# The low halves of split weights: 50 subtractions made by VectorE in place of GpSimd

## The edit

GpSimd's 50 `w_low` steps are taken out of its list. VectorE makes them, with the same operation and the same semaphores. For n = 1 each follows its `w_high`; those of n = 2 and 3 stand between VectorE's steps of L1 and L2, after ScalarE's `w_high` of the same chunk. ScalarE's list has the same steps with a few `w_high(2, i)` moved by one to three places against `l1_tanh`, `l1_squares` and `l1_rows`.

```diff
 # VectorE
+            def w_low(n, i):
+                hi, lo = split_parts(n, i)
+                dve.wait_ge(s_high[n], i + 1)
+                nc.vector.tensor_tensor(lo, loaded_chunk(n, i), hi, ALU.subtract).then_inc(s_split[n], 1)
...
             w_high(1, 0)
+            w_low(1, 0)
             l0_out(1)
             w_high(1, 1)
+            w_low(1, 1)
             w_high(1, 2)
+            w_low(1, 2)
             l1_rope(0, 0)
...
             l1_cd(0)
             l1_cs(1, 0)
+            w_low(2, 0)
+            w_low(2, 1)
             l1_x3T(0)
             l1_cs(1, 1)
             l1_cp(1, 0)
+            w_low(2, 2)
             l1_cp(1, 1)
+            w_low(2, 3)
             l1_gu(0, 0)
+            w_low(2, 4)
+            w_low(2, 5)
             l1_gu(0, 1)
...
             m_rows(2, 1, 0)
+            w_low(2, 14)
             m_xT(2, 1)
+            w_low(2, 15)
+            w_low(3, 0)
+            w_low(3, 1)
             m_s(2, 0, 0)
...
             m_h(2, 0, 0)
+            w_low(3, 5)
             m_h(2, 0, 1)
+            w_low(3, 6)
             m_h(2, 1, 0)
+            w_low(3, 7)
+            w_low(3, 8)
             m_w2(2, 0)
...
 # GpSimd
-            def w_low(n, i):
-                hi, lo = split_parts(n, i)
-                pool.wait_ge(s_high[n], i + 1)
-                nc.gpsimd.tensor_tensor(lo, loaded_chunk(n, i), hi, ALU.subtract).then_inc(s_split[n], 1)
...
             l0_rsqrt(1)
-            w_low(1, 0)
             l1_rsqrt(1, 0)
-            w_low(1, 1)
-            w_low(1, 2)
             l1_spread(0)
```

More of the change, by code:

```diff
@@ L1112, in _ @@
             l1_cs(1, 1)
+            l1_tanh(0, 0)
             w_high(2, 5)
             w_high(2, 6)
-            l1_tanh(0, 0)
+            w_high(2, 7)
             l1_cpT(1, 0)
             l1_cpT(1, 1)
-            w_high(2, 7)
+            l1_tanh(0, 1)
             w_high(2, 8)
             w_high(2, 9)
-            l1_tanh(0, 1)
             l1_cpv(1, 0)
             l1_cpv(1, 1)
+            l1_tanh(0, 2)
             w_high(2, 10)
             w_high(2, 11)
+            l1_squares(1, 2)
+            l1_rows(1, 2)
             w_high(2, 12)
-            l1_tanh(0, 2)
-            l1_squares(1, 2)
             w_high(2, 13)
-            l1_rows(1, 2)
-            w_high(2, 14)
-            w_high(2, 15)
             l1_tanh(1, 0)
             l1_tanh(1, 1)
+            w_high(2, 14)
             l1_tanh(1, 2)
+            w_high(2, 15)
             m_q(2, 0, 0)
@@ L1476, in _ @@
             w_high(1, 3)
+            w_low(1, 3)
             w_high(1, 4)
+            w_low(1, 4)
             w_high(1, 5)
+            w_low(1, 5)
             l1_s(0, 0)
@@ L1485, in _ @@
             w_high(1, 6)
+            w_low(1, 6)
             w_high(1, 7)
+            w_low(1, 7)
             l1_spread(1)
             w_high(1, 8)
+            w_low(1, 8)
             l1_dense(0)
             w_high(1, 9)
+            w_low(1, 9)
             l1_s(1, 0)
@@ L1494, in _ @@
             w_high(1, 10)
+            w_low(1, 10)
             l1_p(1, 1)
             w_high(1, 11)
+            w_low(1, 11)
             w_high(1, 12)
+            w_low(1, 12)
             l1_cs(0, 0)
@@ L1501, in _ @@
             w_high(1, 13)
+            w_low(1, 13)
             l1_dense(1)
@@ L1504, in _ @@
             w_high(1, 14)
+            w_low(1, 14)
             w_high(1, 15)
+            w_low(1, 15)
             w_high(1, 16)
+            w_low(1, 16)
             w_high(1, 17)
+            w_low(1, 17)
             l1_cd(0)
             l1_cs(1, 0)
+            w_low(2, 0)
+            w_low(2, 1)
             l1_x3T(0)
@@ L1512, in _ @@
             l1_cp(1, 0)
+            w_low(2, 2)
             l1_cp(1, 1)
+            w_low(2, 3)
             l1_gu(0, 0)
+            w_low(2, 4)
+            w_low(2, 5)
             l1_gu(0, 1)
+            w_low(2, 6)
+            w_low(2, 7)
             l1_cd(1)
             l1_gu(0, 2)
+            w_low(2, 8)
+            w_low(2, 9)
             l1_x3T(1)
+            w_low(2, 10)
             l1_down(0)
             m_rows(2, 0, 0)
+            w_low(2, 11)
             l1_gu(1, 0)
+            w_low(2, 12)
             l1_gu(1, 1)
+            w_low(2, 13)
             l1_gu(1, 2)
@@ L1533, in _ @@
             m_p(2, 1, 0)
+            w_low(3, 2)
             m_s(2, 1, 1)
@@ L1536, in _ @@
             m_p(2, 1, 1)
+            w_low(3, 3)
             m_at(2, 0, 1)
             m_at(2, 1, 0)
+            w_low(3, 4)
             m_wo(2, 0)
@@ L1551, in _ @@
             m_h(2, 1, 1)
+            w_low(3, 9)
+            w_low(3, 10)
             m_xT(3, 0)
+            w_low(3, 11)
+            w_low(3, 12)
             m_w2(2, 1)
             m_rows(3, 1, 0)
+            w_low(3, 13)
             m_xT(3, 1)
+            w_low(3, 14)
+            w_low(3, 15)
             m_s(3, 0, 0)
@@ L1652, in _ @@
             l0_rsqrt(1)
-            w_low(1, 0)
             l1_rsqrt(1, 0)
-            w_low(1, 1)
-            w_low(1, 2)
             l1_spread(0)
-            w_low(1, 3)
             l1_cspread(0, 0)
             l1_cspread(0, 1)
-            w_low(1, 4)
-            w_low(1, 5)
-            w_low(1, 6)
             l1_spread(1)
-            w_low(1, 7)
             l1_rsqrt(0, 1)
             l1_cspread(1, 0)
-            w_low(1, 8)
-            w_low(1, 9)
             l1_cspread(1, 1)
[L1671 to L1674, removed]
             l1_rsqrt(1, 1)
-            w_low(1, 14)
-            w_low(1, 15)
-            w_low(1, 16)
             l1_rsqrt(0, 2)
[L1680 to L1692, removed]
             l1_rsqrt(1, 2)
[L1694 to L1697, removed]
             m_rsqrt(2, 0, 0)
@@ L1700, in _ @@
             m_keys(0, 0)
-            w_low(3, 0)
             m_keys(0, 1)
@@ L1705, in _ @@
             m_values(0, 0)
-            w_low(3, 1)
             m_values(1, 0)
-            w_low(3, 2)
             m_rsqrt(2, 0, 1)
@@ L1712, in _ @@
             m_rsqrt(2, 1, 1)
[L1713 to L1718, removed]
             m_rsqrt(3, 0, 0)
-            w_low(3, 9)
-            w_low(3, 10)
-            w_low(3, 11)
             m_rsqrt(3, 1, 0)
[L1724 to L1727, removed]
             m_rsqrt(3, 0, 1)
```

## The program it belongs to

```python
x = L0(x, ctx)                    # softmax(x mem.T) mem, a gate, rmsnorm
# L1: self-attention, cross-attention, then two experts
mi = rms_norm(x, ln_post_attn_w)
v_out = silu(mi @ v_gate) * (mi @ v_up) @ v_down       # 256 -> 688 -> 256
l_out = silu(mi @ l_gate) * (mi @ l_up) @ l_down
x = x + where(vm, v_out, l_out)
# L2 and L3, each:
q = (layernorm(x) * g + b) @ Wq                        # 256 -> 16 heads x 64
k, v = split(ctx @ Wkv)
x = x + tanh(attn_gate) * (softmax(q k.T / 8, masked) v) @ Wo
x = x + tanh(ff_gate) * (gelu((layernorm(x) * g2 + b2) @ W1) @ W2)
```

## Where the time went without the edit

| what | value |
| --- | --- |
| time, median of 2 runs | 214.5 us (214.16 to 214.83) |
| profiled execution, its own time | 214.2 us |
| its span, slowest core | 212.4 us |
| spans of the 8 cores | 204.5 to 212.4 us |
| TensorE matmuls busy | 170.9 us (80%) |
| VectorE busy | 141.0 us (66%), 281 instructions |
| ScalarE busy | 114.8 us (54%) |
| GpSimd busy | 109.8 us (52%), 104 instructions |
| chain of waits, by engine | PE 40%, DVE 23%, ACT 15%, DMA 8%, POOL 6% |

### Its profile

The page is one execution under the profiler, slowest core; times in us unless marked ns, Lnnn a source line. Parts: engine busy times, 40 slices in busy tenths (PEclk is TensorE's granted clock), DMA queues, the critical chain, the costliest instruction groups (busy, mean ns, idle before and its releaser), DMA issues.

```text
span 212.4 us, 4593 instructions; the slowest of 8 cores (204.5 to 212.4 us)
## 1 busy us (share of the span) xinstructions
PE 170.9 (80%) x1772; PEld 131.7 (62%) x1772; DVE 141.0 (66%) x281; ACT 114.8 (54%) x342; POOL 109.8 (52%) x104
## 2 busy tenths in 40 slices
PE   0798979969797961999499974987669699889694
PEld 0677757644383431996296863875558498677594
DVE  0062488897987659546957499748773869856641
ACT  2245795187399984775210247664434536783440
POOL 9800377929794669678610273788652854001100
PEclk9999999988999998599999998899967979999999
DMA  5999995001999000000000497000000000000001
GB/s 81 302 345 320 344 350 207 0 0 40 290 281 372 14 0 0 3 0 3 0 3 2 151 321 319 5 3 2 0 0 3 0 3 0 3 0 3 0 3 49
DMA packets 4052, 20.30 MB, mean 96 GB/s; under 512 B 576, under 2 KB 1472, under 8 KB 2112
## 3 DMA queue, kind: packets, MB, share of 16 engines
q1 hardware_dynamic: 4032, 20.02, 28.6%
HBM read 19.75 MB, written 0.26 MB: 94 GB/s over the span
## 4 chain that ended last, share of the span: by engine, by line
PE 40%; DVE 23%; ACT 15%; DMA 8%; POOL 6%; issue 5%; SPq 2%; POOLq 0%; ACTq 0%; DVEq 0%
PE bank_D L363 9%; PE bank_C L363 9%; DMA wB<-in_w 8%; PE bank_A L363 7%; PE bank_B L363 7%; ACT e L918 5%; ACT wA L848 3%; POOL wA L1620 2%; DVE e L1334 2%; POOL stats L1584 2%; SPq L332 2%; DVE pT L1398 2%; ACT km L848 2%; DVE y L1411 2%; DVE k L1371 1%
## 5 line engine op out<-in xcount | busy, mean ns | idle before, releaser
L1620 POOL TENSOR_TENSOR wA<-wA 128x512 f16<-128x512 f32 x34 | 41.6, 1236 | 15.1 <-DVE wA L1394 9.7
L1584 POOL TENSOR_TENSOR stats<-stats,neghalf 128x1 f32<-128x1 f32 x16 | 9.1, 567 | 43.1 <-DVE stats L1204 42.4
L1620 POOL TENSOR_TENSOR wB<-wB 128x512 f16<-128x512 f32 x16 | 19.3, 1236 | 3.3 <-ACT wB L848 3.3
L1394 DVE CAST wA<-wA 128x512 f16<-128x512 f32 x18 | 13.2, 763 | 2.8 <-POOL wA L1620 2.8
L848 ACT ACTIVATE wA<-wA 128x512 f16<-128x512 f32 x16 | 9.8, 631 | 8.7 <-POOL wA L1620 5.6
L1334 DVE TENSOR_TENSOR e<-e,mx 128x512 f32<-128x512 f32 x16 | 13.9, 867 | 0.6
L1589 POOL TENSOR_SCALAR stats<-stats 128x1 f32<-128x1 f32 x8 | 2.4, 302 | 19.7 <-ACT pT L864 19.7
L848 ACT ACTIVATE wB<-wB 128x512 f16<-128x512 f32 x16 | 9.8, 632 | 3.6 <-POOL wB L1620 3.6
L363 PE MATMUL bank_A<-k,wA 128*128 128x128 f16 x96 | 8.1, 266 | 4.2 <-DVE k L1371 4.2
L1630 POOL TENSOR_TENSOR km<-wA,cst 128x1024 f32<-128x1024 f32 x4 | 7.8, 1944 | 6.3 <-PE bank_B L633 3.9
L363 PEld LDWEIGHTS bank_A<-k,wA 128*128 128x128 f16 x96 | 7.8, 124 | 4.4 <-issue 4.4
(11 more groups left out here) (314 smaller groups left out, 503.0 us busy)
## 6 DMA issues: line engine op xcount, KB each, us to landing
wA<-in_w SPq DMA_DIRECT2D x7, 1024.0 KB, 14.8
wB<-in_w SPq DMA_DIRECT2D x6, 1024.0 KB, 12.4
wA<-in_w SPq DMA_DIRECT2D x2, 1536.0 KB, 20.3
wA<-in_w SPq DMA_DIRECT2D x1, 768.0 KB, 15.5
w<-in_w_gate SPq DMA_DIRECT2D x1, 512.0 KB, 7.1
par<-in_params SPq DMA_DIRECT2D x1, 269.0 KB, 7.3
xT<-in_x_T SPq DMA_DIRECT2D x1, 256.0 KB, 5.3
x<-in_x_rows SPq DMA_DIRECT2D x1, 256.0 KB, 7.5
```

Source lines behind the costliest of these rows:

```text
L1394: nc.vector.tensor_copy(split_parts(n, i)[0], loaded_chunk(n, i)).then_inc(s_high[n], 1)
L1584: nc.gpsimd.tensor_tensor(stats[g][:, 9:10], stats[g][:, 8:9], neghalf[:], ALU.pow).then_inc(sems["r"], 1)
L1620: nc.gpsimd.tensor_tensor(lo, loaded_chunk(n, i), hi, ALU.subtract).then_inc(s_split[n], 1)
```

## Measured

New time over old: 1.045, so slower.

The changed kernel takes 222.45 us (median of 11 runs, 220.13 to 223.32), the kernel before 213.88 us in the same comparison (10 runs, 211.02 to 214.86). The ratio is 1.045, with a 95% interval of 1.0395 to 1.0506: slower by 4.5%, outside the predicted range.

The account below looks back on a forecast made before the run. VectorE and transfers were to bound 26 to 77 us, TensorE's matmuls, interrupted by VectorE's operand preparation, most of the chain from 90 us. 214.5 - 12 + 5 = 207.5 us, range 202 to 215 us.

Parts of the forecast that it names:

- VectorE's sum: VectorE's busy time over the whole kernel: 141 us plus 34.5 us of subtractions minus 18 us, so 157 us.
- About 12 us: Saving on the chain, as casts, low halves and row normalisations shorten without GpSimd subtractions beside them: about 12 us.
- counted with 1.7 us: Part of the saving: the weight-chunk cast on the chain was to fall from 2.14 to 0.42 us.
- About 4 us: Cost of some eight new subtractions directly ahead of VectorE operations on the chain, 0.35 to 0.7 us each.
- another 1 us: Cost before 60 us, where VectorE's slack is thin: 12.4 us more in, some 9 us back.
- The rival that was named: GpSimd's remaining products limit the saving to 4 us, VectorE's queue and later operands lose 8 us: 218.5 us; no separate chance.

## Afterwards

### Why the prediction was wrong

**The outcome and its main cause.** 207.5 us was forecast, with a range of 202 to 215 us, and 222.45 us measured, against 213.88 us before. The main cause is a wait of ScalarE. It casts the 16 weight chunks of layer L2 (n = 2) to f16, in place, and may cast chunk i only when the low half of chunk i - 2 is made. Once VectorE makes that half, in its order behind softmax and expert steps, ScalarE stands before its casts for 19.5 us (3.6 us before), with exponentials, tanh steps and copies behind them that VectorE and TensorE need in turn. With the same 50 subtractions on VectorE in the same places, and only this wait loosened by splitting each chunk of L2 into a place six chunks before it, ScalarE did not wait for them at all and the kernel took 215.42 us. Its ratio to the kernel before is 1.0019 (0.9956 to 1.0082), where the changed kernel's is 1.045. The same loosening of the kernel before gave 213.55 us, a ratio of 1.0024, so it is worth nothing by itself. By the median of the eight cores 7.1 us of a loss of 9.7 us are this wait, and 2.6 us are left.

**VectorE's sum came out, by two errors that nearly cancel.** Forecast were 34.5 us added, 18 us back because GpSimd's subtractions no longer stretch VectorE's operations, and 157 us in all. Measured were 36.8 us added (26.2 + 10.6), 21.8 us back (141.0 - (156.0 - 36.8)) and 156.0 us. GpSimd gave up 57.4 us (109.8 - 52.4), not 61 us (50 x 1.24 is 62). The sum of an engine's busy time said nothing of the outcome.

**"About 12 us" back on the chain: a step mis-sized, and in part misread.** The low half ahead of the experts' matmuls and the cast in front of it did become short, 1.53 to 0.70 us and 1.35 to 0.44 us. With the wait gone, the kernel gains 1.9 us from 70 to 103 us and 5.5 us from 140 to 181 us on the kernel before: 7.4 us, not 12, net of the subtractions added there. Part of what was counted never belonged to GpSimd's subtractions. The 2.14 us cast at 37.87 us, counted with 1.7 us, started when the subtraction before it had ended, beside the first of two products of GpSimd, which stay. In the kernel before:

```profile
36.49 1.27 POOL L1620 TENSOR_TENSOR wA<-wA 128x512 f16<-128x512 f32 x1 [1.50 <-DVE wA L1394]
37.82 3.96 POOL L316 TENSOR_TENSOR k<-kcT,cst 128x1024 f32<-128x1024 f32 x2
...
37.87 2.14 DVE L1394 CAST wA<-wA 128x512 f16<-128x512 f32 x1 [1.12 <-POOL wA L1620]
39.93 0.68 DVE L1316 TENSOR_REDUCE mx<-bank_A 128x8 f32<-128x512 f32 x1
```

It takes 2.14 us afterwards too. Another step became longer. In the changed kernel GpSimd is free when the first key product of L2 can start, makes two in a row, and VectorE's low half of y beside them takes 1.99 us where it took 0.43 us:

```profile
130.77 3.79 POOL L1679 TENSOR_TENSOR km<-wA,cst 128x1024 f32<-128x1024 f32 x2 [1.54 <-PE bank_D L633]
...
131.79 1.03 DVE L1414 CAST y<-y 128x256 f16<-128x256 f32 x1
132.85 1.99 DVE L1416 TENSOR_TENSOR y<-y 128x256 f16<-128x256 f32 x1
134.77 0.68 DVE L1399 TENSOR_TENSOR wB<-wB 128x512 f16<-128x512 f32 x1
135.37 1.28 DVE L1399 TENSOR_TENSOR wA<-wA 128x512 f16<-128x512 f32 x2
136.57 0.68 DVE L1316 TENSOR_REDUCE mx<-bank_D 128x8 f32<-128x512 f32 x1
```

**"About 4 us" and "another 1 us" for VectorE's order: the step that failed.** It priced each new subtraction by its own length ahead of a VectorE operation, and put the wait of ScalarE for the subtraction at nothing. That wait is the main cause above. The diff showed it: ScalarE's list was changed too, and the cast's wait on the low half stands in the kernel. Of the two terms, the one for the time before 60 us was 2 to 3 us and not 1 us: with the 18 subtractions of L1 (n = 1) on GpSimd again the kernel took 219.12 us, and the matmul at 70 us was 0.5 us behind and not 2.5 us. Between 120 and 140 us 6.0 us are lost, 4.1 us of them through the subtractions of L3 (n = 3; 1.9 us are lost with those on GpSimd), and the later gain of 5.3 us covers them: with n = 3 on GpSimd again the kernel took 223.12 us.

**The rival that was named** gave 218.5 us: products of GpSimd that stay, a full queue before 77 us and delayed operand steps later. All three are seen: the cast of 2.14 us stays, VectorE is busy for 9.72 of the 10 us from 40 to 50 us, and 6.0 us are lost between 120 and 140 us. With ScalarE's wait removed they and the gains nearly cancel, at a ratio of 1.0019. The rival had the direction and missed the largest term.

**ScalarE's changed order** belongs to the change: at a distance of two chunks the old order with VectorE's list waits in a circle. It is not the main cause, since the kernel with the wait loosened keeps it. It is costly where GpSimd subtracts: with the subtractions of L2 on GpSimd and the others on VectorE the kernel took 226.34 us with ScalarE's new order and 216.50 us with the old one.

The Trainium skill, in "Trainium Architecture — The Big Picture", section "Inside one NeuronCore", says that each engine has its own instruction stream and that they meet only through semaphores. The trace of the changed kernel agrees: exponentials whose shift was ready at 86.4 us started at 89.2 us, behind a cast ahead of them in ScalarE's stream that had waited 4.55 us for VectorE's subtraction.

### What to carry to other kernels

When work is moved to another engine, list who waits for its result and what stands behind that waiter in its own in-order list; a subtraction of 0.69 us held up exponentials for 2.8 us. Two engines that hand chunks to each other through a place only two chunks away run in step, so move a producer into a list full of dependent work only with a wider distance between its chunks: here that brought 222.45 us down to 215.42 us. Look at what ran beside a long operation by its start and end before putting its length down to a neighbour: the cast of 2.14 us stood beside a product that the change kept. A sum of busy times can be right to 1 us and the forecast wrong by 15 us.

### What the runs showed of the hardware

VectorE subtracts 128x512 from f32 and f16 operands in 0.69 us, GpSimd in 1.16 us (medians of 691 and 1162 ns), so the work is shorter on VectorE.

Beside one of GpSimd's products, VectorE's casts and its operations on two SBUF tensors are not slowed by a share; they are held until the product ends. The cast that takes 0.42 us alone took 2.13 us beside a product of some 2 us, and the subtraction behind it took 2.27 us and ended at 42.15 us, after the second product, which ended at 41.60 us (37.49 + 4.11). Operations of other kinds were not held: a reduction that reads PSUM took its usual 0.68 us beside a product (39.93 us, kernel before), and one that reads SBUF took 0.67 us (144.38 us, changed kernel). By the Trainium skill, "SBUF — State Buffer", section "SBUF: two separate sides", GpSimd and a VectorE operation with two SBUF inputs or in a two-port mode take turns at a shared pair of ports, held for a whole instruction, and the loser is blocked; these rows agree with that. What was not expected is that an idle GpSimd can make it worse: its products start earlier and come in a row, beside a step of the chain, as the low half of y of 1.99 us shows.
